# A cross-attention and MLP kernel: the first two and last two batches get sequences of their own

### What does this kernel compute?

```python
x = layer_norm(hidden_states, ln1_w, ln1_b)
q = (x @ q_w + q_b).reshape(B, LQ, H, HD).transpose(0, 2, 1, 3)
k = (encoder_hidden_states @ k_w + k_b).reshape(B, LK, H, HD).transpose(0, 2, 1, 3)
v = (encoder_hidden_states @ v_w + v_b).reshape(B, LK, H, HD).transpose(0, 2, 1, 3)
scores = jnp.einsum('bhqd,bhkd->bhqk', q, k) * scale
scores = jnp.where(mask, scores, mask_value)
attn = jax.nn.softmax(scores, axis=-1)
out = jnp.einsum('bhqk,bhkd->bhqd', attn, v)
out = out.transpose(0, 2, 1, 3).reshape(B, LQ, D)
hidden = out @ cproj_w + cproj_b + residual
y = layer_norm(hidden, ln2_w, ln2_b)
y = jax.nn.gelu(y @ fc_w + fc_b, approximate=True)
return hidden + (y @ proj_w + proj_b)
```

### What does the change do?

`first`, the dropped-out iterations and the hooks (`after`, `warm_ahead`, `done_ahead`) go. Each engine now has three parts: `begin`, a written-out sequence that covers batches 0 and 1 as far as the loop's first step; the loop of iterations 2 to 5 with the `step` of before; and `end`, a written-out sequence that covers the last two batches and goes on into the MLP of chunk 0 up to its ninth tile. The banks of PSUM go by tables for these parts (`BEGIN`, `END`), and some first uses lie in banks that are still free (`ELSEWHERE`). Weights are loaded and split in smaller pieces with a semaphore each. The counts of warming matmuls come from a table, and they stand behind the wait for the bank and ahead of the wait for the data: 141 in all, where there were 406. `h_hi` and `h_lo` move to the place of the stacks, and MLP weight tile 8 to where they lay. In chunk 0 the next chunk's layer norm is turned at tiles 11 to 14, where it was 3, 6, 9 and 12.

```diff
-        def iterations(eng, step, first=None):
-
-            if first:
-                first()
-            for it in range(-2, 2):
-                step(it, it % 2)
+        def iterations(eng, begin, step, end):
+
+            begin()
             with eng.Fori(1, B // 2 - 1) as pair:
                 for q in range(2):
                     step(pair * 2 + q, q)
-            for it in range(B - 2, B + 2):
-                step(it, it % 2)
+            end()
...
-        ACC, FC, TR = (0, 1, 6, 7), 2, 4
+        ACC, FC, TR = (0, 1, 4, 5), 2, 6
...
+        ELSEWHERE = {("ctx", 0, 0): PV, ("ctx", 1, 0): PV + 1, ("qk", 1, 1): PV, ("qk", 2, 2): PV + 1, ("v", 0, 0): ST, ("v", 1, 0): ST + 1}
+
+        WARM = {("MX", 1, 0): 12, ("MX", 2, 0): 5, ("ST", 30, 0): 20, ("ST", 31, 0): 18, ("V", 31, 0): 20, 
+                ("attT", 0, 0): 11, ("begin", 0, 0): 36, ("mT", 0, 0): 19}
...
+            def begin():
+                load_x(0, 0); load_weight_piece(0, 0); load_small(mrow_raw[:, :], mask, "maskrow_loaded"); load_ctx(0, 0)
+                load_weight_piece(1, 0); load_v_half(0); load_ln1(); load_qk_bias(); load_weight_piece(0, 1); load_weight_piece(1, 1)
+                store_mask(); load_weight_piece(0, 2); load_weight_piece(1, 2); load_v_half(1); load_x(0, 1); load_c_weight()
+                store_qk(0, 0); load_weight_piece(0, 3); load_weight_piece(1, 3); fill_stacks(0, 0)
+                store_qk(0, 1); load_mask_columns(); fill_stacks(0, 1)
...
+            def begin():
+                transpose_ctx(0, 0, 0); transpose_ctx(0, 0, 1); transpose_x(0, 0, 0); transpose_x(0, 0, 1); project_k()
+                project_qk(0, 0)
+                project_qk(0, 1); project_v(0, 0, 0); project_v(0, 0, 1)
+                project_qk(0, 2); scores(0, 0, 0); scores(0, 0, 1); scores(0, 0, 2); scores(0, 0, 3); transpose_max(0, 0)
+                transpose_x(0, 1, 0); transpose_x(0, 1, 1); scores(0, 1, 0); scores(0, 1, 1)
+                project_qk(0, 3); scores(0, 1, 2); scores(0, 1, 3); transpose_ctx(0, 1, 0); transposed_scores(0, 0, 0)
...
+            def end():
+                project_qk(0, 27); transposed_scores(0, 24, 0); scores(0, 26, 0); transpose_ctx(0, 7, 0); values(0, 0, 23, 0)
...
+                scores(0, 31, 1); transposed_scores(0, 30, 1); transpose_y(0, 0, 0); scores(0, 31, 2); scores(0, 31, 3)
+                values(0, 0, 29, 0); values(0, 0, 29, 1); transposed_scores(0, 30, 2); transposed_scores(0, 30, 3); transpose_max(0, 31)
+                transpose_y(0, 1, 1); transpose_y(0, 2, 2); transposed_scores(0, 31, 0); transposed_scores(0, 31, 1)
+                values(0, 0, 30, 0); values(0, 0, 30, 1); transposed_scores(0, 31, 2); project_c(0, 6, 0); transposed_scores(0, 31, 3)
+                transpose_y(0, 3, 3); values(0, 0, 31, 0); project_c(0, 6, 1); values(0, 0, 31, 1); fc(0, 0, 0); fc(0, 1, 1)
+                fc(0, 2, 2); transpose_att(0, 7, 0); proj(0, 0, 0); transpose_att(0, 7, 1); proj(0, 1, 1); project_c(0, 7, 0)
+                project_c(0, 7, 1); proj(0, 2, 2); fc(0, 3, 3); fc(0, 4, 4); fc(0, 5, 5); fc(0, 6, 6); proj(0, 3, 3); proj(0, 4, 4)
+                proj(0, 5, 5); fc(0, 7, 7); proj(0, 6, 6); fc(0, 8, 8); proj(0, 7, 7); proj(0, 8, 8); fc(0, 9, 9)
```

More of the change, by code:

```diff
@@ L206, in emptied @@
             b = it + off
-            if not batch(b) or (kind == "ctx" and isinstance(b, int) and b == 0):
+            if kind == "y":
+                return ("y_affine", (off + 1) * KT)
+            if not batch(b):
                 return None
@@ L211, in emptied, with parity, absolute, place @@
                     "ctx": ("ctx_lo_done", b * 2 + (n + 1))}[kind]
[L213 to L231, removed]
-        def iterations(eng, step, first=None):
-            if first:
-                first()
-            for it in range(-2, 2):
-                step(it, it % 2)
+        def parity(kind, n):
+            return n if kind == "y" else [u[:2] for u in USES].index((kind, n)) % 2
+        def absolute(it, kind, n, off):
+            return isinstance(it, int) and (kind, n, it * NG + off if kind in ("qk", "m") else it + off)
+        def place(it, kind, n, off):
+            return ELSEWHERE.get(absolute(it, kind, n, off), MS + parity(kind, n))
+        def in_bank(it, kind, n, off):
+            return psum[:, place(it, kind, n, off), :]
+        def bank_of(it, kind, n, off):
+            key = absolute(it, kind, n, off)
+            at = place(it, kind, n, off)
+            if key:
+                table = BEGIN if key in BEGIN else END
+                ahead = [(0, u) for u in table[:table.index(key)]]
+                if table is END:
+                    ahead = [(B - 3, u) for u in USES] + ahead
+            else:
+                k = USES.index((kind, n, off))
+                ahead = [(it - 1, u) for u in USES] + [(it, u) for u in USES[:k]]
+            same = [(i, u) for i, u in ahead if place(i, *u) == at]
+            if same:
+                wait(nc.tensor, *emptied(same[-1][0], *same[-1][1]))
+            return psum[:, at, :]
+        def last_in(bank):
+            return [u for u in BEGIN if ELSEWHERE.get(u) == bank][-1]
+        def iterations(eng, begin, step, end):
+            begin()
             with eng.Fori(1, B // 2 - 1) as pair:
@@ L250, in chunks, with turning @@
             body(CHUNKS - 1, False)
+        def turning(first):
+            return (11, 12, 13, 14) if first else (3, 6, 9, 12)
         def has_next(c):
@@ L276, in load_x @@
                 b = it + off
[L277 to L280, removed]
+                if not isinstance(b, int) or b > 0:
+                    wait(sp, "x_loaded", b * 16)
+                    address_follows()
                 sp.dma_start(hidden[:, bass.ds(b * TT, TT), :] if not isinstance(b, int) else hidden[:, b * TT:(b + 1) * TT, :],
@@ L285, in load_ctx @@
                 b = it + off
[L286 to L289, removed]
+                if not isinstance(b, int) or b > 0:
+                    wait(sp, "ctx_tr", b * 2)
+                    address_follows()
                 sp.dma_start(ctx_sb[:, :, :], x_rows(ctx_in, b)).then_inc(s["ctx_loaded"], 16)
@@ L360, in fill_stacks @@
                 address_follows()
-                wait(sp, "qk_stored", (G + 1) * 16)
+                sp.wait_ge(s["qk_stored"], (G + 1) * 16)
                 by_dim = qk_rows[off % 2].rearrange("(h d) f -> d h f", h=GH)
@@ L417, in store @@
+            iterations(sp, begin, step, end)
             def store(c, first):
@@ L492, in normalise @@
                 if batch(b):
-                    wait(pool, "pv_taken", (b + 1) * 16)
+                    pool.wait_ge(s["pv_taken"], (b + 1) * 16)
                     a = att[:, t, :].rearrange("p (h d) -> p h d", h=H)
@@ L545, in step @@
                 add_c_bias(it, 1, 0)
-                after(it, 3)
             def ln2(j):
                 inverse_std(j, 1, "y_var", "y_rstd")
[L551 to L557, removed]
             def pb(j):
-                wait(pool, "y_normed", j + 1)
+                if isinstance(j, int) and j == 0:
+                    pool.wait_ge(s["pb_loaded"], 16)
@@ L568, in body @@
+            iterations(pool, begin, step, end)
             def body(c, first):
@@ L625, in exps @@
                     wait(act, "maskbias_ready", it + off // NG + 1)
-                wait(act, "st_mm", n + 1)
+                act.wait_ge(s["st_mm"], n + 1)
                 wait(act, "p_lo_done", n - 1)
@@ L634, in context_hi @@
                 b = it + off
-                if not batch(b) or done_ahead(b):
+                if not batch(b):
                     return
-                wait(act, "ctx_tr", b * 2 + (j + 1))
-                act.activation(cs[:, 0, 2 * j:2 * j + 2, :], ctx_bank(b, j).rearrange("p (k q) -> p k q", k=2),
+                act.wait_ge(s["ctx_tr"], b * 2 + (j + 1))
+                act.activation(cs[:, 0, 2 * j:2 * j + 2, :], in_bank(it, "ctx", j, off).rearrange("p (k q) -> p k q", k=2),
                                ACT.Copy).then_inc(s["ctx_hi_done"], 1)
@@ L643, in first_part @@
                 if batch(b):
-                    wait(act, "v_added", b * 2 + (kc + 1))
+                    act.wait_ge(s["v_added"], b * 2 + (kc + 1))
                     wait(act, "pv_mm", (b - 1) * 8)
@@ L685, in x_hi @@
                 b = it + off
-                if not batch(b) or done_ahead(b):
+                if not batch(b):
                     return
                 wait(act, "qk_proj", b * NG)
-                wait(act, "x_affine_act", (b + 1) * 2)
-                wait(act, "x_affine_dve", (b + 1) * 2)
+                act.wait_ge(s["x_affine_act"], (b + 1) * 2)
+                act.wait_ge(s["x_affine_dve"], (b + 1) * 2)
                 act.activation(xs[:, 0, :, :], x_t[:, :, :], ACT.Copy).then_inc(s["x_hi_done"], 1)
@@ L725, in step @@
                 exps(it, 0, 3)
-                after(it, 0)
                 qk_high(it, 4)
@@ L757, in step @@
                 mask_columns(it, 1)
```

(128 more changed lines are left out.)

586 lines of the change are left out of this document (318 added, 268 removed), and 14 rows, old and new, of tables (BEGIN, END).

### What did one profiled run look like?

The page is one execution under the profiler, slowest core; times in us unless marked ns, Lnnn a source line. Parts: engine busy times, 40 slices in busy tenths (PEclk is TensorE's granted clock), DMA queues, the critical chain, the costliest instruction groups (busy, mean ns, idle before and its releaser), DMA issues.

```text
span 744.4 us, 13958 instructions
## 1 busy us (share of the span) xinstructions
PE 714.0 (96%) x4950; PEld 622.6 (84%) x4950; DVE 447.4 (60%) x867; ACT 314.0 (42%) x590; POOL 259.6 (35%) x223
## 2 busy tenths in 40 slices
PE   7889989999999999998889999999999999999998
PEld 6888889989989999997767888888888888888886
DVE  5378999888889797877568663522325322242113
ACT  4256776867677777765720211112211112111110
POOL 6117574857576675757615111000000010000000
PEclk9999999999999999999899999999999999999999
DMA  7686465656466473547009000100001000010001
GB/s 228 158 253 160 132 190 141 174 146 179 139 173 169 145 196 104 161 127 215 2 1 274 24 1 0 57 1 0 2 1 56 0 0 0 0 57 0 1 1 57
DMA packets 51155, 69.28 MB, mean 93 GB/s; under 512 B 8344, under 2 KB 29208, under 8 KB 51104
## 3 DMA queue, kind: packets, MB, share of 16 engines
q1 hardware_dynamic: 50832, 68.07, 32.1%
q0 software_dynamic: 272, 0.54, 0.3%
HBM read 47.21 MB, written 20.99 MB: 92 GB/s over the span
## 4 chain that ended last, share of the span: by engine, by line
PE 82%; issue 4%; DVE 4%; DMA 4%; ACT 3%; SPq 1%; POOL 1%; ACTq 0%; DVEq 0%; POOLq 0%
PE psum L1419 8%; PE psum L1420 8%; PE psum L1421 8%; PE psum L1405 8%; PE psum L1404 8%; PE psum L1406 8%; PE psum L1158 7%; PE psum L1160 7%; PE psum L1159 7%; PE psum L1197 3%; PE psum L1182 3%; PE psum L1286 2%; PE psum L1249 2%; DMA stacks<-qk_rows 2%; PE psum L1288 1%
## 5 line engine op out<-in xcount | busy, mean ns | idle before, releaser
L505 POOL TENSOR_TENSOR p_lo<-p,p_hi 128x512 f16<-128x512 f32 x128 | 155.7, 1220 | 105.9 <-ACT p_hi L630 104.9
L771 ACT ACTIVATE h<-psum,cols 128x512 f32<-128x512 f32 x64 | 44.1, 690 | 291.7 <-PE psum L1406 291.7
L1086 DVE CAST h_hi<-h 128x512 fp32r<-128x512 f32 x64 | 27.6, 432 | 207.3 <-ACT h L771 207.3
L1419 PE MATMUL psum<-w_mlp,h_hi 128*128 128x512 f32 x256 | 100.8, 394 | 0.9 <-DVE hidden L892 0.9
L1405 PE MATMUL psum<-y_lo,w_mlp 128*128 128x512 f32 x256 | 100.3, 392 | 0.0
L1406 PE MATMUL psum<-y_hi,w_mlp 128*128 128x512 f32 x256 | 100.3, 392 | 0.0
L1404 PE MATMUL psum<-y_hi,w_mlp 128*128 128x512 f32 x256 | 100.2, 392 | 0.0
L1421 PE MATMUL psum<-w_mlp,h_lo 128*128 128x512 f32 x256 | 99.7, 390 | 0.0
L1420 PE MATMUL psum<-w_mlp,h_hi 128*128 128x512 f32 x256 | 99.7, 389 | 0.0
L628 ACT ACTIVATE p<-psum,maskbias 128x512 f32<-128x512 f32 x128 | 87.1, 681 | 24.8 <-PE psum L1182 20.7
L630 ACT ACTIVATE p_hi<-psum,maskbias 128x512 f16<-128x512 f32 x128 | 87.4, 682 | 0.0
(11 more groups left out here) (108 smaller groups left out, 1552.0 us busy)
## 6 DMA issues: line engine op xcount, KB each, us to landing
qk_rows<-qk SPq DMA_DIRECT2D x32, 512.0 KB, 2.8
stacks<-qk_rows SPq DMA_DIRECT2D x64, 256.0 KB
stacks<-qk_rows SPq DMA_DIRECT2D x64, 128.0 KB
hidden<-in_x_dram SPq DMA_DIRECT2D x8, 512.0 KB, 4.2
ctx_sb<-in_ctx_dram SPq DMA_DIRECT2D x8, 512.0 KB, 5.3
w_mlp_raw<-in_L_xattn_fc_w_dram SPq DMA_DIRECT2D x16, 256.0 KB, 5.7
w_mlp_raw<-in_L_xattn_proj_w_dram SPq DMA_DIRECT2D x16, 256.0 KB, 6.4
out_dram<-hidden SPq DMA_DIRECT2D x16, 256.0 KB, 2.1
```

The lines of the kernel that those rows point to most:

```text
L505: pool.tensor_tensor(p_lo[:, slot, :], p32[:, u % 2, :], p_hi[:, slot, :], ALU.subtract).then_inc(s["p_lo_done"], 1)
L1419: nc.tensor.matmul(acc, h_hi[:, f % 2, cut], w_mlp[f][:, 2, :], start=(f == 0), stop=False)
```

### What were the times without the change?

| | |
|---|---|
| time, median of 3 (us) | 744.74 (743.52 to 745.61) |
| the profiled execution's own time (us) | 746.25 |
| its span (us) | 744.4 |
| TensorE busy (us, share) | 714.0, 96% |
| VectorE busy | 447.4, 60% |
| ScalarE busy | 314.0, 42% |
| GpSimd busy | 259.6, 35% |
| mean granted clock of TensorE | 0.983 |

### Did it help?

New time over old: 0.9663, so faster.

The kernel after takes 719.76 us, the median of 6 runs (718.79 to 721.00); the kernel before took 745.14 us beside it (6 runs). The ratio is 0.9663, 95% interval 0.9650 to 0.9676: 25.4 us less.

A forecast was written before the change was run, and what follows sets the result against it. The prediction took TensorE to bound the kernel, with time to win only at the two ends of attention: 744.7 less 18 us (10 at the start, 8 at the end) gives 727 us, 8 times in 10 between 716 and 741.

The forecast's parts named there:

- The start's term: First 120 us: 10 us won back, a third of the 34.7 us TensorE loses there.
- The step on the moved work: At the start, both value projections, the third query/key projection and all group 0 scores come ahead of the fourth projection.
- The step on the loads: At the start, 1.5 MB newly queued ahead of the first store of rows takes 7 us at 207 GB/s.
- The step on the warming: At both ends, real work replaces warming matmuls, cut from 406 to 141; their 20.3 and 6.8 us counted as lost.
- The fear that the clock would fall with less warming: At both ends, part of the 755 us case (slower: chance 0.09): with two thirds of the warming gone, the clock falls.
- The tail's term: From 330 to 400 us: 8 us won back, under half of the 18.2 us of idling and warming.

### Why was the prediction right, and where it was off?

The main cause of the 25.4 us is the order of work at the two ends of attention, on TensorE and in the queue of loads. It is not the removal of warming matmuls, and the loop and the MLP's own pace have almost no part in it. The kernel before without 370 of its 406 warming matmuls took 745.6 us against 744.9 (ratio 1.002); the kernel after with only the projections at the start put back behind the scores took 729.4 us against 719.8; with only the first MLP matmuls put behind the last c projections of attention it took 733.7 us; with both at once, and the gaps filled with warming, 738.3 us. Part of it lies in the queue of loads: one load moved ahead of the first store, in the kernel before without the warming, gave 5.6 us.

**The forecast was 727 us, between 716 and 741; 719.8 us came.** The way and the places were right: TensorE's loss at both ends of attention. The forecast took 10 us back at the start and 8 at the tail. Read at the starts of the same operations in both traces, 14.8 us were won by the loop's first group, 9.3 behind the loop's end, and 1.1 between. Both sizes were shares of the idle and warming time and not the length of a chain, so that the tail's came near is in part luck.

**The start's term was too small, 10 for 14.8 us.** It was set as a third of the 34.7 us lost to warming and idling (a third is 11.6), on no row that said how long the chain behind the first scores had to be. Two causes of it were measured. First, in the kernel before VectorE stood 10.42 us for the load of x of batch 1, which was queued behind the first fill of the stacks, with the low parts of group 1, the first value projection and the maxima of group 0 behind that wait in its order; TensorE's second value projection waited until 35.45 us for VectorE to take the first. Moving this one load ahead, in the kernel before without warming, gave 5.6 us (7.5 at the loop's first group, in the traces). By the Trainium skill ("TensorE: Matmul & The Clock Gate", Architectural detail) VectorE's queue is strictly first in, first out; the trace agrees, as the low parts came at 32.6 us with the high parts ready from about 25 us. Second, TensorE did the second value projection and the third query/key projection behind the scores, which wait for the first filled stacks until 29.5 us in the kernel before and 30.9 in the kernel after. Put back so in the kernel after, it stood 7.7 us there, the clock fell to 0.50, and 9.6 us were lost. With the gap warmed it was 5.2 us late at group 7 for 8.8, and 7.7 for 9.6 at the loop's first group, behind another fall of the clock; so the order is the larger part. In the kernel before the warming held the clock at 1.00 from 24 to 60 us, so up to there it is the order's part that bears on this change. The two causes were measured in different kernels, and 5.6 and 9.6 us are not shown to add up.

**The step on the moved work had its place wrong.** The prediction has both value projections, the third query/key projection and all scores of group 0 come ahead of the fourth projection. In the kernel before they already did (that projection starts at 46.8 us, the last of the others at 41.5). What moved is the second value and the third query/key projection, from behind scores of group 0 to ahead of all of them.

**The step on the loads had the wrong sign.** The prediction counted the 1.5 MB queued ahead of the first store as 7 us of delay. The store left 1.5 us later (22.07 for 20.61 us), for VectorE's order and not for the queue, and one of these loads, that of x, was what VectorE had been standing for. The chain of the kernel before runs through this load and VectorE's wait, from 25.68 to 35.45 us, right behind the store at which the prediction stops reading it; the prediction has no term for it.

**The step on the warming was half right.** That real work would come in its place was right. Counting all its 27.1 us as loss was not: most of it stood in gaps that are there anyway, and it held the clock. Without 370 warming matmuls the kernel before reached the loop 4.2 us later and made up 4.5 us at the tail. In the kernel after, dropping 105 of 141 costs 2.6 us. The fear that the clock would fall with less warming did not come true: the mean clock rose from 0.983 to 0.995. The warming that is left has its share in that, for without those 105 it was 0.983 again.

**The tail's term was nearly right, 8 for 9.3 us.** The prediction has three fc tiles go ahead of the last projections. Before, two fc tiles (24 matmuls) already stood ahead of both of the last c projections; after, three fc and two projection tiles (60) do. Those 36 more, at 0.225 us each, are 8.1 us of work that no longer stands behind attention, and 7.6 us were won behind the last addition to `hidden`. With none of them ahead, TensorE waited 7.5 us for the normalised attention output, the clock fell to 0.50, and 13.9 us were lost (12.1 between the two traces, of which 12.0 lie behind the last addition). The last addition started at the same time with the 60 ahead as without (374.1 and 374.2 us).

Left open: the 1.1 us won between the loop's first group and the first behind it; how the tail's 13.9 us divide between wait and clock, since the clock fell there in the warmed run as well; and the shares of the other changes (the rest of both orders, the bank tables, the weights in smaller pieces), which were not measured one by one.

### What carries over to other kernels?

At the start and the end of a software pipeline, write out an order of its own instead of dropping operations from the steady one: put matmuls that need only early inputs ahead of the first long round trip through memory, and work of the next stage into the last chain's waits. Look at the other engines' waits as well as TensorE's; one load queued late held VectorE, and with it everything in its order, for 10 us. Take warming matmuls off the busy time before reading it, but don't count all of it as time to be won.

### What did the runs show of the hardware?

The clock also fell without one long stop. In the kernel after it was at 0.50 from 291 to 294 us, late in attention, behind stretches in which TensorE still worked in part; the longest single wait between 275 and 300 us was 2.0 us:

```profile
284.00:288.00 4.00, 3.40 (x29) 3.17 (x27) 2.86 (x8) 2.39 (x5) 4.00 (x5) 1.00 0.77 188
288.00:291.00 3.00, 1.56 (x24) 1.55 (x25) 2.05 (x6) 0.91 (x3) 0.17 (x1) 0.96 0.53 191
291.00:294.00 3.00, 3.00 (x27) 2.86 (x25) 0.69 (x1) 1.25 (x3) 1.16 (x1) 0.50 0.02 5
```

Group 29 came 10.8 us behind group 28 in this trace, and 6.9 to 8.0 us in those of the four kernels made from the kernel after, where the clock did not fall there. Some 3 us of this execution's time can be put down to it; that is an estimate from these intervals.

A gap was dearer than its length: 7.7 us of waiting at the start, for 1.1, put the loop's first group 9.6 us back. At the tail the waits from 345 us on add up to 12.7 us, for 3.6 in the kernel after, 9.1 more, and the stretch from group 31 to the end was 13.2 us longer. The clock was at 0.50 behind both gaps.
